# Mixture-of-experts layers: routing weights multiplied onto the experts' outputs instead of their hidden values, in pieces of 500 columns, with a reworked gate

### What is the reference?

```
logits = xn @ Wr + br                       # 8 experts
top_vals, top_idx = top_k(logits, 2)
w = softmax(top_vals)                       # two weights for each token
w_full = sum over k of w[k] * one_hot(top_idx[k])
y = 0
for e in range(8):
    h = gelu(xn @ W1[e] + b1[e])            # 128 hidden values
    y = y + (h @ W2[e] + b2[e]) * w_full[..., e, None]
```

### Which lines change?

- The expert stage has 3 pieces of 500, 500 and 496 columns instead of 4 of 374.
- The hidden values go down unweighted, each expert into one of two PSUM banks. ScalarE copies the spread weight from PSUM to SBUF, VectorE multiplies the expert's output by it, and adds the product to the result in SBUF. One spread matmul serves both halves, with a selector that comes from DRAM with the weights.
- Biases, and the shared expert of L2, gather in a PSUM bank of their own, and start the sum of a piece.
- The ring has 11 buffers (15 in L3), and 8 up projections (12 in L3) stand ahead of the transposes instead of 17.
- The gate has 12 tiles of 128 tokens (the last one overlaps its neighbour). L2 no longer takes the softmax over all experts first. In L0 and L2 the two weights come from a tanh, whose table set is loaded together with Gelu's; in L1 and L3 from Exp.

```diff
-GT = 88
-GTILES = COLS // GT
-G_RING = 16
-GATE_EXP = {"L0": 9, "L1": 9, "L2": 3, "L3": 11}
-SELECTED = 4
+WIDE = [(0, 500), (500, 1000), (1000, COLS)]
+WIDEST = 500
+GT = 128
+TILE_AT = [*range(0, COLS - GT, GT), COLS - GT]
+GTILES = len(TILE_AT)
+T_BANK = 1024
+TURN_AT = {"L0": 8, "L1": 8, "L2": 8, "L3": 12}
+GATE_AT = {"L0": 3, "L1": 4, "L2": 3, "L3": 5}
+GELU_AND_TANH = "gelu_and_others"
...
-        units = [(c, e, n) for c in range(CHUNKS) for e, n in order]
+        units = [(c, e, n) for c in range(len(WIDE)) for e, n in order]
+        width = [b - a for a, b in WIDE]
+        turn_at = TURN_AT[L]
+        ring = turn_at + 3
...
-            weight, acc = ps("weight", 2, PIECE), ps("acc", 2, PIECE)
-            LG = weight[:, :, :].rearrange("p a n -> p (a n)")
-            TB = weight.bitcast(BF16)
-            g = [sb(f"g{k}", [128, 2, CHUNK]) for k in range(G_RING)]
-            gw = [sb(f"gw{k}", [128, 2, CHUNK]) for k in range(2)]
+            out_e = [ps(f"out{k}", PIECE) for k in range(2)]
+            shared_bank = ps("weight_plain", 2, PIECE)
+            weight, plain = shared_bank[:, 0, :], shared_bank[:, 1, :]
+            LG = shared_bank[:, :, :].rearrange("p a n -> p (a n)")
+            TB = shared_bank.bitcast(BF16)
+            g = [sb(f"g{k}", [128, 2, WIDEST]) for k in range(ring)]
+            product = [sb(f"product{k}", [128, WIDEST]) for k in range(2)]
+            weight_in = [sb(f"weight_in{k}", [128, WIDEST]) for k in range(3)]
             val, work, hot1, hot2, w = (sb(n, [GT, R, E]) for n in ("val", "work", "hot1", "hot2", "w"))
-            m1, m2, r, ex, rd = (sb(n, [GT, R]) for n in ("m1", "m2", "r", "ex", "rd"))
+            m1, m2, r, ex = (sb(n, [GT, R]) for n in ("m1", "m2", "r", "ex"))
+            both = sb("both", [GT, E])
...
-                            mm = pe.matmul(hid[u % 2][:, h, 0:CHUNK], self.w(L + "w1", n * 128, 128)[rows(h), :],
+                            mm = pe.matmul(hid[u % 2][:, h, 0:width[c]], self.w(L + "w1", n * 128, 128)[rows(h), :],
                                            xn[rows(h), cols(c)], start=True, stop=True)
                         mm.then_inc(hidden_ready, 1)
 
                     def spread(s):
+                        if s:
+                            pe.wait_ge(weight_copied, s)
                         c, e = s // E, s % E
-                        for h in range(2):
-                            if s:
-                                pe.wait_ge(weighed[h], s * per)
-                            pe.matmul(weight[:, h, 0:CHUNK], self.selector[:, 128 * (h * E + e):128 * (h * E + e) + 128],
-                                      parts_T[:, cols(c)], start=True, stop=True).then_inc(spread_ready[h], 1)
+                        pe.matmul(weight[:, 0:width[c]], self.selector[:, 128 * e:128 * e + 128], parts_T[:, cols(c)],
+                                  start=True, stop=True).then_inc(spread_ready, 1)
 
                     def down(u):
                         c, e, n = units[u]
-                        if u % NB == 0 and c >= 2:
-                            pe.wait_ge(acc_taken, c - 1)
+                        pe.wait_ge(activated, u + 1)
                         if e is None:
-                            pe.wait_ge(activated, u + 1)
-                            source = g[u % G_RING]
+                            if u % NB == 0 and c:
+                                pe.wait_ge(plain_taken, c)
+                            target, start, stop = plain, u % NB == 0, False
                         else:
-                            pe.wait_ge(weighed[0], turn[u] + 1)
-                            pe.wait_ge(weighed[1], turn[u] + 1)
-                            source = gw[turn[u] % 2]
+                            s, k = turn[u] // per, turn[u] % per
+                            if k == 0 and s >= 2:
+                                pe.wait_ge(weighed, s - 1)
+                            target, start, stop = out_e[s % 2], k == 0, k == per - 1
                         for h in range(2):
-                            mm = pe.matmul(acc[rows(h), c % 2, 0:CHUNK], self.w(L + "w2", n * 64, 64), source[:, h, :],
-                                           start=u % NB == 0, stop=False)
+                            mm = pe.matmul(target[rows(h), 0:width[c]], self.w(L + "w2", n * 64, 64), g[u % ring][:, h, 0:width[c]],
+                                           start=start, stop=stop)
                         mm.then_inc(multiplied, 1)
 
                     def add_biases(c):
                         if c == 0:
                             pe.wait_ge(b2_step, 4)
+                        elif not shared:
+                            pe.wait_ge(plain_taken, c)
                         for s in range(3):
-                            mm = pe.matmul(acc[:, c % 2, 0:CHUNK], b2_parts[:, s, :], parts_T[:, cols(c)], start=False, stop=s == 2)
-                        mm.then_inc(acc_ready, 1)
+                            mm = pe.matmul(plain[:, 0:width[c]], b2_parts[:, s, :], parts_T[:, cols(c)], start=s == 0 and not shared, stop=s == 2)
+                        mm.then_inc(plain_ready, 1)
 
                     for t in range(GTILES):
-                        mm = pe.matmul(LG[0:GT, 2 * E * t:2 * E * t + 2 * E], xn[:, GT * t:GT * t + GT], self.w(L + "wr"),
+                        mm = pe.matmul(LG[:, 2 * E * t:2 * E * t + 2 * E], xn[:, TILE_AT[t]:TILE_AT[t] + GT], self.w(L + "wr"),
                                        start=True, stop=True)
                     mm.then_inc(logits, 1)
                     pe.wait_ge(*self.ffn_loaded[L])
-                    for u in range(G_RING + 1):
+                    for u in range(turn_at):
                         up(u)
                     pe.wait_ge(parts_cut, 4)
                     pe.wait_ge(cleared, CLEARED)
                     for t in range(GTILES):
-                        mm = pe.transpose(TB[0:96, t // 9, (t % 9) * GT:(t % 9) * GT + GT],
-                                          parts[:, t, :, :].rearrange("p s r -> p (s r)"), identb[0:GT, 0:GT])
+                        k, at = TILE_AT[t] // T_BANK, TILE_AT[t] % T_BANK
+                        mm = pe.transpose(TB[0:96, k, at:at + GT], parts[:, t, :, :].rearrange("p s r -> p (s r)"),
+                                          identb[:, :])
                     mm.then_inc(turned, 1)
+                    for u in range(turn_at, ring + 1):
+                        up(u)
                     pe.wait_ge(copied, 2)
-                    pe.wait_ge(self.selected, SELECTED)
                     spread(0)
+                    spread(1)
                     for u in range(len(units)):
                         c, e, n = units[u]
-                        if e is not None and turn[u] % per == per - 1 and u != gated[-1]:
-                            spread(turn[u] // per + 1)
+                        if u % NB == shared:
+                            add_biases(c)
                         down(u)
-                        if u % NB == NB - 1:
-                            add_biases(c)
-                        if u + G_RING + 1 < len(units):
-                            up(u + G_RING + 1)
+                        if e is not None and turn[u] % per == per - 1 and turn[u] // per + 2 < len(WIDE) * E:
+                            spread(turn[u] // per + 2)
+                        if u + ring + 1 < len(units):
+                            up(u + ring + 1)
 
                 @block.scalar
                 def _(act):
+                    def activate(u):
+                        act.wait_ge(hidden_ready, u + 1)
+                        if u >= ring:
+                            act.wait_ge(multiplied, u - ring + 1)
+                        act.activation(g[u % ring][:, :, 0:width[units[u][0]]], hid[u % 2][:, :, 0:width[units[u][0]]], func,
+                                       bias=self.w(L + "b1", units[u][2], 1)).then_inc(activated, 1)
+
+                    def copy_weight(s):
+                        act.wait_ge(spread_ready, s + 1)
+                        if s >= 3:
+                            act.wait_ge(weighed, s - 2)
+                        n = width[s // E]
+                        act.activation(weight_in[s % 3][:, 0:n], weight[:, 0:n], ACT.Copy).then_inc(weight_copied, 1)
+
+                    if func == ACT.Gelu:
+                        act.preload_act_table_set(GELU_AND_TANH)
                     act.wait_ge(*self.ffn_loaded[L])
+                    for u in range(ring):
+                        if u == GATE_AT[L]:
+                            act.wait_ge(compared, 1)
+                            if func == ACT.Gelu:
+                                act.activation(ex[:, :], ex[:, :], ACT.Tanh, scale=0.5).then_inc(compared, 1)
+                            else:
+                                act.activation(ex[:, :], ex[:, :], ACT.Exp, scale=-1.0).then_inc(compared, 1)
+                        activate(u)
+                    copy_weight(0)
```

(168 more changed lines are left out.)

### What did one profiled run look like?

The page is one execution under the profiler, slowest core; times in us unless marked ns, Lnnn a source line. Parts: engine busy times, 40 slices in busy tenths (PEclk is TensorE's granted clock), DMA queues, the critical chain, the costliest instruction groups (busy, mean ns, idle before and its releaser), DMA issues. The chain is left out here.

```text
span 3133.9 us, 38222 instructions
## 1 busy us (share of the span) xinstructions
PE 2557.8 (82%) x12344; PEld 1020.2 (33%) x12344; DVE 2573.6 (82%) x3374; ACT 1395.0 (45%) x2362; POOL 2040.8 (65%) x1537
## 2 busy tenths in 40 slices
PE   5888878788877877787877887769988978989898
PEld 1222212122222222121212222129836368832622
DVE  5999999999999999999999988976645538745555
ACT  4444444454444444454544444335444325553443
POOL 6989999999999999999999888862301011100100
PEclk7999999999999999999999877889889989989899
DMA  4313132313223232233232223120000042100000
GB/s 135 92 56 94 54 94 65 89 60 88 79 74 89 59 94 64 84 96 89 60 89 72 62 75 94 50 80 1 0 1 1 1 130 62 39 1 1 1 1 11
DMA packets 89919, 186.86 MB, mean 60 GB/s; under 512 B 13008, under 2 KB 42576, under 8 KB 89104
## 3 DMA queue, kind: packets, MB, share of 16 engines
q1 hardware_dynamic: 89744, 184.70, 20.0%
HBM read 152.23 MB, written 32.42 MB: 59 GB/s over the span
## 5 line engine op out<-in xcount | busy, mean ns | idle before, releaser
L531 POOL TENSOR_TENSOR ssm_weighed<-ssm_state,ssm_c_rep 128x750 f32<-128x750 f32 (+2 forms) x960 | 1357.9, 1427 | 146.8 <-DVE ssm_state L473 125.1
L426 ACT ACTIVATE work<-work,a_neg 128x750 f32<-128x750 f32 (+2 forms) x960 | 784.1, 818 | 1013.5 <-PE work L269 1005.7
L269 PE MATMUL work<-ssm_stack,selector 96*128 96x512 bf16 (+3 forms) x2986 | 780.2, 345 | 444.6 <-DVE ssm_state L473 412.2
L473 DVE TENSOR_TENSOR_SCAN ssm_state<-work,ssm_dbx 128x750 f32<-128x750 f32 (+2 forms) x1022 | 1013.7, 1048 | 4.8 <-ACT work L426 4.6
L319 PE MATMUL ysum<-ssm_weighed,ssm_weights 128*64 128x375 f32 (+1 forms) x3584 | 844.3, 551 | 0.7 <-POOL ssm_weighed L531 0.7
L455 DVE TENSOR_TENSOR ssm_dbx<-work,ssm_b_rep 128x750 f32<-128x750 f32 (+2 forms) x640 | 553.3, 865 | 80.2 <-PE work L269 78.9
L269 PEld LDWEIGHTS work<-ssm_stack,selector 96*128 96x128 bf16 x2986 | 186.8, 98 | 1297.9 <-DVE ssm_state L473 836.7
L473 DVE TENSOR_TENSOR_SCAN ssm_state<-work,ssm_pool_dbx 128x187 f32<-128x187 f32 (+2 forms) x514 | 523.3, 1049 | 5.2 <-ACT work L426 4.6
L521 POOL TENSOR_TENSOR ssm_pool_dbx<-ssm_rows_in,ssm_b_rep 128x750 f32<-128x750 f32 (+2 forms) x320 | 457.0, 1428 | 12.8 <-DMA ssm_rows_in<-dx_rows 12.8
L319 PEld LDWEIGHTS ysum<-ssm_weighed,ssm_weights 128*64 128x64 f32 x3584 | 188.6, 143 | 304.0 <-issue 282.4
L1335 DVE TENSOR_TENSOR fL3gw<-fL3weight,fL3g 128x374 f32<-128x374 f32 x128 | 64.1, 543 | 56.7 <-PE fL3weight L1248 56.7
(11 more groups left out here) (437 smaller groups left out, 2781.2 us busy)
## 6 DMA issues: line engine op xcount, KB each, us to landing
ssm_rows_in<-dx_rows SPq DMA_DIRECT2D x512, 187.5 KB, 3.3
split<-ssm_part SPq DMA_DIRECT2D x60, 281.2 KB, 4.1
ssm_stack<-split SPq DMA_DIRECT2D x30, 562.5 KB, 6.9
ssm_rows_in<-dx_rows SPq DMA_DIRECT2D x44, 187.0 KB, 3.3
ssm_rows_in<-dx_rows SPq DMA_DIRECT2D x84, 93.5 KB, 2.7
skewL<-atL2pad SPq DMA_DIRECT2D x16, 282.0 KB, 3.0
dx_rows<-ssm_val SPq DMA_DIRECT2D x12, 375.0 KB, 3.6
atL2sh<-skewL SPq DMA_DIRECT2D x16, 280.5 KB, 2.9
```

The lines of the kernel that those rows point to most:

```text
L269: mm = pe.matmul(work[:, start + a:start + b], selector[:, 128 * (k % 16):128 * (k % 16) + 128], stack[gr.i % 2][k // 16][:, 2 * h + t, a: ...
L426: act.activation(work[:, at:at + gr.width], work[:, at:at + gr.width], ACT.Exp, scale=a_neg[:, PAIRS * gr.layer + k:PAIRS * gr.layer + k + ...
L473: op = dve.tensor_tensor_scan(state[u % RING][:, a:a + gr.L], work[:, at + a:at + a + gr.L], source[:, a:a + gr.L], 0.0, ALU.mult, ALU.add)
L531: pool.tensor_tensor(weighed[u % PAST][:, 0:gr.width], state[u % RING][:, 0:gr.width], repeated(c_rep, gr, h), ALU.mult).then_inc(weighed_ ...
```

### How fast was the old version?

| what | value |
|---|---|
| time, median of 3 | 3127.06 us |
| the profiled execution, its own time | 3135.66 us |
| its span in the profile | 3133.9 us |
| span up to the start of the first mixture (gate of L0) | 2274 us |
| gate stages of L0, L1, L2, L3 | 30.5, 24.7, 30.2, 26.2 us |
| expert stages of L0, L1, L2, L3 | 54.5, 56.5, 120.0, 123.0 us |
| one activation of 128x748 from PSUM (ScalarE, L1317) | 883 ns |
| one product of 128x374 (VectorE, L1335) | 543 ns |
| one table load of ScalarE (L1309) | 1.28 us |
| one gate operation of 88x272 (VectorE, L0) | 440 ns |

### What was expected?

The prediction took TensorE to bound the expert stages. It summed 55 us from the experts and 31 from the gates, less 8 for stalls and low clock, to 78 us: 3127 becomes 3049 us, range 3028 to 3074.

### What happened to the run time?

New time over old: 0.9754, so faster.

The changed kernel takes 3052.95 us (median of 4 runs, 3050.67 to 3058.37) against 3126.52 us (median of 4, 3121.25 to 3136.17): a ratio of 0.9754, 95% interval 0.973 to 0.9778. The profiled execution took 3050.73 us, its span is 3048.9 us.

What follows compares the result with a forecast made beforehand.

Steps and rivals of the forecast that it cites:

- stalls around the weight bank and a low clock: Stalls around the single weight bank, and the gate's low clock (0.73) under wider up projections, cost 8 us.
- the expert term: Expert stages: L3 123 to 98 us, L2 120 to 107, L0 54.5 to 47, L1 56.5 to 47; 55 us saved.
- The other two terms: Expert stages, one unit at 500 columns: 0.98 us for the down pair and 1.04 us for the up pair.
- Two terms: Gate stages: fewer columns and tiles save 3 us; L1 saves 7 us in all and L3 3 us.
- The saving from fewer tiles: Gate stages: fewer columns and tiles save 3 us more.
- The strongest way to a slower kernel: Expert stages: weight copies between Gelu activations each reload a table at 1.28 us, 123 us, ending about 3172 us; slower 0.02.
- nearly a tie: Expert stages once up projections have run out: VectorE, about 1.3 us for product and sum, nearly ties.

### Why was the prediction right, and where its terms were off?

**The main cause.** Each of the four mixture layers (L0 to L3) has a gate stage and then an expert stage. The expert stages are bound for the most part by what TensorE has to issue, and the change gives it less: they fell from 360.7 to 312.8 us, 47.9 of the 80.8 us that the profiles place. Two runs split it. With pieces of 374 columns and everything else changed they took 334.0 us, so the wider pieces, 150 units (one expert block in one piece) instead of 200 with a fixed share in each, are worth 21.2 us. With the old expert stage behind the new gate they took 359.5, so the new order in pieces of the old width is worth 25.5. Most of that is one spread matmul (the one that copies an expert's weight to 128 partitions) for both halves of the batch: a unit fell from 2.03 to 1.87 us, and 160 fewer spreads at 0.16 us are 25 us. Two smaller effects nearly cancel beside it. In the last experts of L2 TensorE no longer waits for VectorE's product, up to 0.35 us an expert; and at the end of a stage it idles longer, 2.70 us at this width and 3.26 in the changed kernel instead of 0.91, until VectorE has added up the last expert. That TensorE is the bound is shown by the run with every spread made twice: 120 extra matmuls of 500 columns, 0.21 us each or 25 us, lengthened the stages by 22.4 us, with every wait left as it was. The rest was absorbed in the last units of L0, L1 and L3, where VectorE with 1.39 us a unit is slower than TensorE with 1.30.

**The time.** Forecast 3049 us in a range of 3028 to 3074, measured 3052.95 (ratio 0.9754). The sum was 55 us for the experts and 31 for the gates, less 8 for stalls around the weight bank and a low clock. The gates with the 8 taken off them came out (23 against 22.3), the expert term was 7 us too large, and a term of 10.6 was missing; the last two nearly cancelled in the profiles, so the closeness of the total is partly luck.

**Experts: forecast 55 us, measured 47.9.** The mechanism was right and one size was off. The prediction took a spread of 374 columns as half of a pair, 0.42 / 2 = 0.21 us, and so one of 500 as 0.26 us. It takes 0.32: a single spread of 374 columns takes 0.26, so of the 0.42 of the old pair of spreads the second was only its columns, 0.16, and about 0.10 us is paid each time TensorE goes from fp32 matmuls to the bf16 spread and back, also where two spreads stand there. Halving the number of spreads does not halve that. 120 spreads x 0.06 us are 7 us, as much as the miss. The other two terms were 0.98 and 1.04 us forecast, 0.99 and 1.04 measured in the timeline.

**Gates: forecast 31 us, measured 22.3.** The 8 us held back for stalls and the low clock were put on no stage. The expert stage of L0 ran at a granted clock of 1.00 from its start, and of stalls around the weight bank there are 0.68 us at its start. L0 and L2 came near what was expected (9.1 and 9.3 of 11 and 10): VectorE's wait for the exponential of L0 fell from 8.23 to 1.18 us. Most of it is order. With all up projections ahead of the transposes again, and the exponential behind nine activations with its two table loads, the gates took 106.1 instead of 88.5 us, so order and the shared table set give 17.6 us and the shorter chain about 5. Two terms came short. The saving from fewer tiles came on VectorE alone, whose chain in L0 took 7.8 us without its waits instead of 9.9 (0.36 us for one of its wide operations instead of 0.44); the logit matmuls gained nothing: 24 records with 128 columns of weights were busy 5.28 us, 34 with 88 columns 5.14, both at a granted clock of 0.50. And L1 and L3 gained 3.4 and 0.5 us of a forecast 7 and 3. L0, L1 and L2 all end at 20.9 to 21.0 us, which left L1, at 24.4 before, less to gain. In L3 VectorE was done with the weights at 2925.0 us, but the transposes started at 2927.25, behind 12 up projections, and the first spread at 2932.38, behind four more, each in step with an activation of 1.09 us: there ScalarE's activations set the gate now. In L1 the transposes started as soon as VectorE was done, at 2415.29, and the first spread, at 2420.42, stood behind four up projections as well.

**What was not in the sum: 10.6 us in the attention of L0 and the norm behind it.** The kernel before builds the selector, the matrix of ones that its spreads take as weights, on GpSimd in this attention; the changed one loads it from DRAM. Building it ended before the attention did and nobody waited for it, so the prediction gave it no term. Put back alone, with nothing reading its result, it cost 8.4 us in the median (13 by the ratios to the kernel before) and 10.6 in the attention and its norm. Two other kernels with it showed 177.2 and 177.7 us there, four without it 163.6 to 166.8; from the attention's first matmul to the norm's the three with it take 148.5 us, the four without 139.6 to 140.1. It stretched three of VectorE's products from 0.93 to between 2.74 and 3.05 us, TensorE waited for them 0.41, 0.61 and 1.85 us, and its granted clock behind them was 0.66 and 0.57 instead of 1.00. How much of the cost is the clock was not tried apart.

**The strongest way to a slower kernel** was a table load at each of ScalarE's weight copies between the Gelu activations, 123 us. None came: copies take 0.58 us and follow activations directly; the set loaded once under the logit matmuls of L0 serves Gelu, tanh and copy. ScalarE and VectorE stayed within a unit's 2.35 us, with 1.67 and 1.35 us, as forecast, while up projections were left; behind them VectorE, forecast as nearly a tie, was the slower one (1.39 against 1.30 us).

### What carries over to other kernels?

Where one engine is full in a stage, add up its starts from the timeline, operation by operation, and price the first matmul of a kind apart from those that follow it: a second one of the same kind costs its columns, the first also the change of kind. Doubling one kind of operation is a cheap way to show which engine bounds a stage. A sum that agrees with a count should still be split by stage: here 25.5 against 25 us hid a gain and a loss. Before calling work on a side engine free, look at what the other engines' operations take while it runs: its own end time says nothing of whom it held up, and a gap on TensorE may be paid twice when its granted clock is lower behind it, as it was here.

### What did the runs show of the hardware?

- GpSimd's selects, which read and write SBUF, hold up VectorE's product of two SBUF operands until they end: in the run with the selector put back, 2.74 to 3.05 us instead of 0.93, each ending 0.8 us behind the select. In the same run operations of VectorE that read PSUM kept their 0.52 and 0.92 us under the selects. By the Trainium skill, page "SBUF — State Buffer", section "Who interferes with whom", a VectorE instruction with two SBUF inputs contends with a GpSimd instruction that reads SBUF and not with one that only writes it; the stretched products, all three under the selects, agree, and so does the one under the fill, with 0.93 us.
- A low clock can last into the next stage. With the old order in the gate TensorE idled 2.83 us in the gate of L0; from the end of this gap to the first spread the granted clock was 0.50, and 0.75 in the first 10 us of the expert stage, where the changed kernel had 1.00. That the gap is the cause was not tried apart.
- Fewer, larger tiles gave the logit matmuls of L0 nothing, where weights change with each matmul and only 16 columns follow: 24 records with 128 columns of weights were busy 5.28 us, 34 with 88 columns 5.14 us, at a granted clock of 0.50 in both kernels.
